# Attention spill, residual and result with one contiguous DRAM region per transfer

**Profile.** The page is one execution under the profiler, slowest core; times in us unless marked ns, Lnnn a source line. Parts: engine busy times, 40 slices in busy tenths (PEclk is TensorE's granted clock), DMA queues, the critical chain, the costliest instruction groups (busy, mean ns, idle before and its releaser), DMA issues.

```text
span 1177.0 us, 15147 instructions; the slowest of 8 cores (1154.5 to 1177.0 us)
## 1 busy us (share of the span) xinstructions
PE 920.8 (78%) x5362; PEld 508.0 (43%) x5362; DVE 781.0 (66%) x550; ACT 383.5 (33%) x995; POOL 15.3 (1%) x26
## 2 busy tenths in 40 slices
PE   3999998888888887999999986947566472657557
PEld 2455476667776663444444432413222130223222
DVE  3846079888888889666666633756474755746574
ACT  4766546666666665433333310000000000000000
POOL 0000000000000000000000000000000000000000
PEclk9999999888899998999999997978778686978779
DMA  9898749999999999999999999999999999999996
GB/s 279 278 221 216 254 144 291 325 326 315 328 314 319 315 327 312 327 331 324 336 335 340 325 334 316 303 321 326 301 341 324 323 317 324 291 333 326 305 289 226
DMA packets 54937, 358.42 MB, mean 305 GB/s; under 512 B 6512, under 2 KB 6672, under 8 KB 16592
## 3 DMA queue, kind: packets, MB, share of 16 engines
q1 hardware_dynamic: 46512, 324.03, 83.6%
q0 software_dynamic: 2992, 16.78, 6.5%
q10 hardware_dynamic: 5360, 16.65, 4.3%
HBM read 353.25 MB, written 12.58 MB: 311 GB/s over the span
## 4 chain that ended last, share of the span: by engine, by line
DMA 58%; DVE 21%; PE 12%; issue 7%; ACT 1%; DVEq 0%; SPq 0%; ACTq 0%
DMA ring_s<-ws 55%; DVE acc_s L532 14%; PE bank L304 9%; DVE Z_s L532 4%; DMA ring_s<-wl 2%; PE bank L435 1%; PE bank L279 1%; DVE nmax_s L607 1%; PE bank L503 1%; DVE lnst_s L546 1%; DMA ring_s<-x 1%; DVE Z_s L627 1%; ACT Z_s L799 0%; DVE Z_s L559 0%; ACT xnT_s L709 0%
## 5 line engine op out<-in xcount | busy, mean ns | idle before, releaser
L532 DVE SCALAR_TENSOR_TENSOR acc_s<-ring_s,gbc_s,acc_s 128x2048 f32<-128x2048 f32 (+1 forms) x194 | 443.3, 2285 | 186.8 <-DMA ring_s<-ws 177.2
L483 PE MATMUL bank<-Z_s 128*128 128x512 bf16 x992 | 237.7, 405 | 163.3 <-DVE Z_s L532 162.4
L483 PEld LDWEIGHTS bank<-Z_s 128*128 128x128 bf16 x992 | 101.2, 103 | 299.5 <-issue 197.8
L435 PE MATMUL bank<-xnT_s,Z_s 128*128 128x512 bf16 x1024 | 227.3, 385 | 2.4 <-ACT Z_s L856 2.4
L435 PEld LDWEIGHTS bank<-xnT_s,Z_s 128*128 128x128 bf16 x1024 | 101.2, 99 | 125.6 <-issue 9.0
L532 DVE SCALAR_TENSOR_TENSOR acc_s<-ring_s,gbc_s 128x2048 f32<-128x2048 f32 (+1 forms) x33 | 75.4, 2286 | 102.0 <-DMA ring_s<-ws 98.7
L856 ACT ACTIVATE Z_s<-bank,cf_s 128x512 bf16<-128x512 f32 x128 | 87.7, 687 | 129.4 <-PE bank L435 129.4
L326 PE MATMUL bank<-xnT_s,Z_s 128*128 128x208 bf16 (+3 forms) x1280 | 121.6, 254 | 0.8 <-ACT Z_s L778 0.7
L326 PEld LDWEIGHTS bank<-xnT_s,Z_s 128*128 128x128 bf16 x1280 | 116.0, 98 | 1.5 <-issue 1.2
L376 PE MATMUL bank<-Z_s,xnT_s 128*120 128x512 bf16 (+1 forms) x320 | 89.7, 438 | 11.3 <-ACT Z_s L778 11.3
L532 DVE SCALAR_TENSOR_TENSOR Z_s<-ring_s,gbc_s,acc_s 128x2048 bf16<-128x2048 f32 (+1 forms) x33 | 75.4, 2285 | 14.2 <-DMA ring_s<-ws 11.7
(11 more groups left out here) (69 smaller groups left out, 569.8 us busy)
## 6 DMA issues: line engine op xcount, KB each, us to landing
ring_s<-ws SPq DMA_DIRECT2D x275, 1024.0 KB, 10.3
ring_s<-x SPq DMA_DIRECT2D x15, 1024.0 KB, 16.3
ring_s<-wl SPq DMA_DIRECT2D x18, 512.0 KB, 6.1
Z_s<-gw SPq DMA_DIRECT2D x8, 512.0 KB, 15.5
Z_s<-ws SPq DMA_DIRECT2D x4, 1024.0 KB, 21.4
xnT_s<-yd POOLq DMA_DIRECT2D x1, 4096.0 KB, 22.8
yd<-Z_s POOLq DMA_DIRECT2D x9, 416.0 KB, 9.3
cb_s<-xoT ACTq DMA_DIRECT2D x7, 512.0 KB, 16.2
```

The source lines that it names most:

```text
L435: mm = tensor.matmul(ps, m1v[g % SLOTS][:, kt, ft * 128:(ft + 1) * 128], xnT3[:, kt, WIN + tb * 512:WIN + (tb + 1) * 512], start=(kt == 0) ...
L483: mm = tensor.matmul(ps, m2v[k % 2][:, ft, :], u[:, 16 * half + ft, tb * 512:(tb + 1) * 512], start=(half == 0 and ft == 0), stop=(half == ...
L532: vector.scalar_tensor_tensor(dst, slot(k)[:, w], gbc[:, e:e + 1], slot(k - 1)[:, w] if e == 0 else acc[:, w], op0=ALU.mult, op1=ALU.add). ...
```

**Timings so far.**

| what | value |
|---|---|
| median time | 1175.79 us (1175.05 to 1224.21) |
| the profiled execution's own time | 1178.89 us |
| its span, the slowest core | 1177.0 us |
| TensorE, VectorE, ScalarE busy | 920.8, 781.0, 383.5 us |
| DMA, all queues | 358.42 MB, mean 305 GB/s |
| share of the chain that ended last: ring loads of `ws` | 55% |
| store of a chunk to `yd`, issue to landing | 9.3 us (nine of 416 KB) |
| read back of `yd`, issue to landing | 22.8 us (4096 KB) |
| GpSimd's time to issue one store | 853 ns (median) |

**Computes.**

```python
xn = layernorm(x)                                   # x: (4, 4096, 1024)
q, k = rms_norm(xn @ wq), rms_norm(xn @ wk)         # 8 heads of 128
y = softmax(q @ k.T / sqrt(128) + alibi, window 16) @ (xn @ wv)
g = mean over tokens of (relu(xn @ gate_w1.T + gate_b1) @ gate_w2.T + gate_b2)   # 8 experts
mW1 = W1 + sum_e g[e] * TW1[e]                      # (4096, 1024), merged per sequence
mW2 = W2 + sum_e g[e] * TW2[e]                      # (1024, 4096)
out = x + y @ wo + gelu(xn @ mW1.T + mb1) @ mW2.T + mb2
```

**Change tried.**

`yd` becomes ten regions, one for each chunk, in which a partition's 8 x 208 elements lie together; the read back is ten transfers instead of one. The residual and the result become sixteen regions of 128 x 1024. The last residual load takes two regions in one transfer, and the last four stores take half of a region's columns each. The host's packing of `xoT` and unpacking of `out` follow; sizes, queues and the waits' places stay, except that TensorE waits for all ten read backs.

```diff
-    din("xoT", (8, 128, OWN))
+    din("xoT", (16, 128, 1024))
...
-    ap["yd"] = nc.dram_tensor("yd", [128, 8 * OWN], BF16, kind="Internal").ap()
-    ap["out"] = nc.dram_tensor("out", [D, OWN], F32, kind="ExternalOutput").ap()
+    ap["yd"] = nc.dram_tensor("yd", [NCH, 128, 8 * QW], BF16, kind="Internal").ap()
+    ap["out"] = nc.dram_tensor("out", [16, 128, 1024], F32, kind="ExternalOutput").ap()
...
-        sync.dma_start(out=slot(NITEM), in_=ap["xoT"][7]).then_inc(d_ring[NITEM % 4], 16)
+        sync.dma_start(out=slot(NITEM).rearrange("p (h t) -> p h t", t=1024),
+                       in_=ap["xoT"][14:16].rearrange("h p t -> p h t")).then_inc(d_ring[NITEM % 4], 16)
...
-        ydv = ap["yd"].rearrange("p (k t) -> p k t", t=OWN)
+        def spilled(i):
+            qn = chunk(i)[1]
+            return ap["yd"][i][:, 0:8 * qn].rearrange("p (k t) -> p k t", t=qn)
+
         for i in range(NCH):
-            q0, qn, _, _ = chunk(i)
+            qn = chunk(i)[1]
             gpsimd.wait_ge(a_un, UN[("Y", i, 1, 1)] + 1)
-            gpsimd.dma_start(out=ydv[:, :, q0:q0 + qn], in_=yB[i % 2][:, :, 0:qn]
-                             ).then_inc(d_yd[i % 2], 16)
+            gpsimd.dma_start(out=spilled(i), in_=yB[i % 2][:, :, 0:qn]).then_inc(d_yd[i % 2], 16)
         gpsimd.wait_ge(t_f1, 120)
         gpsimd.wait_ge(d_yd[0], 80)
         gpsimd.wait_ge(d_yd[1], 80)
-        gpsimd.dma_start(out=xnT[:, 0:8 * OWN], in_=ap["yd"]).then_inc(d_yt, 16)
+        for i in range(NCH):
+            q0, qn, _, _ = chunk(i)
+            gpsimd.dma_start(out=yT3[:, :, q0:q0 + qn], in_=spilled(i)).then_inc(d_yt, 16)
...
-                        tensor.wait_ge(d_yt, 16)
+                        tensor.wait_ge(d_yt, 16 * NCH)
...
-            scalar.dma_start(out=xo[hf], in_=ap["xoT"][0][:, hf * 1024:(hf + 1) * 1024]
+            scalar.dma_start(out=xo[hf], in_=ap["xoT"][hf]
...
-                scalar.dma_start(out=ap["out"][c * 128:(c + 1) * 128, hf * 1024:(hf + 1) * 1024],
-                                 in_=xo[hf]).then_inc(d_out[hf], 16)
+                scalar.dma_start(out=ap["out"][2 * c + hf], in_=xo[hf]).then_inc(d_out[hf], 16)
...
-                    scalar.dma_start(out=xo[hf], in_=ap["xoT"][c + 1][:, hf * 1024:(hf + 1) * 1024]
+                    scalar.dma_start(out=xo[hf], in_=ap["xoT"][2 * c + 2 + hf]
...
-            scalar.dma_start(out=ap["out"][7 * 128:8 * 128, tb * 512:(tb + 1) * 512],
+            scalar.dma_start(out=ap["out"][14 + tb // 2][:, (tb % 2) * 512:(tb % 2 + 1) * 512],
```

More of the change, by code:

```diff
@@ L974 @@
         m["xh"] = (np.zeros((WIN, D), dtype=np.float32) if t == 0 else ct(xb[OWN - WIN:OWN]))
-        m["xoT"] = ct(own.T.reshape(8, 128, OWN))
+        m["xoT"] = ct(own.T.reshape(8, 128, 2, 1024).transpose(0, 2, 1, 3).reshape(16, 128, 1024))
         m["cb"] = ct(_consts(t))
@@ L982 @@
         b, t = core // 2, core % 2
-        out[b, t * OWN:(t + 1) * OWN] = np.asarray(res.results[core]["out"]).reshape(D, OWN).T
+        o = np.asarray(res.results[core]["out"]).reshape(8, 2, 128, 1024).transpose(0, 2, 1, 3)
+        out[b, t * OWN:(t + 1) * OWN] = o.reshape(D, OWN).T
     return out
```

**Estimate beforehand.** From about 200 us the weight stream was taken to set the pace, DMA time moving the end one for one. 1175.8 - 6 (stores) + 3 (read back) - 4 (residual and result) = 1169 us, range 1157 to 1179.

**Outcome.** New time over old: 1.0187, so slower.

The changed kernel takes 1198.14 us (median of 4 runs, 1198.05 to 1219.43), the kernel before, run beside it, 1176.64 us: 1.0187 times as long, 95% interval 1.0164 to 1.021, so 21.5 us slower. Some executions of every kernel fall into a state in which the cores of one die run some per cent slower: medians are of all runs, ratios and their intervals of the undisturbed runs alone. The profiled execution took 1198.11 us, with a span of 1196.6 us on its slowest core.

The account below looks back on a forecast made before the run.

Parts of the forecast that it names:

- the read back at +3 us: Attention output's read back as ten transfers cut into 416-byte pieces on the SBUF side: charged 3 us of DMA time.
- a longer wait of TensorE is free: wo goes out some 8 us later; TensorE waits more than 15 us but idles for merges afterwards anyway: no charge.
- The stores, credited 6 us: Spill between 200 and 500 us: 128 runs of 3,328 bytes replace 1,024 pieces of 416 bytes per store; 6 us gained.
- The other thirty slices: Of forty 7.5 us slices, 200 to 500 us, those beyond the ten slow ones; said to average 329 GB/s against 298.
- Residual and result, credited 4 us: New DRAM layout for the stretch 800 to 1000 us, at 321 GB/s against 338: 4 us gained of up to 21.
- The way to slower that was named: Dips belong to the writes, not their layout, and the scattered read back holds the stream 10 us more: 1185 us.

**Why the prediction was wrong.**

**Main cause.** The kernel became 21.5 us slower because the attention output is read back by ten transfers that the queue lets out one after the other, where one transfer did it. Each has 1,024 pieces of 416 bytes on the SBUF side, and GpSimd stood still after each until the queue had room again, 62 us in total. The tile of weights `wo`, which is issued behind them, came 47 us later: TensorE waited 62 us for it, not 15, VectorE stood 48 us behind TensorE, and the weight stream ran dry. With the old spill and single read back, and the new layout of residual and result kept, the kernel took 1166.22 us, 0.991 of before. With ten read backs whose SBUF side is one run per partition, issued freely, it took 1169.69 us (0.9941); in this run and the next `wo` meets columns in another order, so the result is not the reference's. With the same ten unbroken runs, but each held until the one before had landed, it took 1193.25 us (1.0135). So the serial issue alone brings back 0.019 of the 0.028 between the new layout alone (0.991) and the whole change (1.0187).

**Why one at a time is slow.** Beside the weight loads into the ring of four buffers a transfer of 416 KB took 8.9 to 12.9 us from one issue to the next, and 4.1 to 4.5 us once these had stopped; from 744 to 757 us about 2.3 us of each such step moved data, and for about 2 us nothing moved. In 35 us of the read back its queue moved 1.39 MB, 40 GB/s, while the ring's queue moved 9.40 MB; the kernel before landed all 4 MB in 22.8 us. The Trainium skill, "DMA: Bandwidth & Descriptors", section "Queues, rings and completion order", says that each DMA engine goes round between its queues packet by packet. The traces fit this where the queue was kept filled: with the ten unbroken runs issued freely the read back's queue sent 887 packets in 40 us, the ring's queue 1,063. With the same runs one at a time it sent 262 to 1,238 in 35 us, and in the changed kernel 412 to 1,288. So with one transfer in flight the queue sent far less beside the ring; at which point of a transfer it falls behind is not shown. Packets differ in size too, about 19 KB for the single read back (4.37 MB in 229, `wo` among them) and 3.4 KB for the ten (1.39 MB in 412). But the unbroken runs had about 5 KB a packet both ways (4.37 MB in 887, 1.42 MB in 262), so size does not explain what one at a time cost.

The Trainium skill, "DMA: Bandwidth & Descriptors", section "SWDGE vs HWDGE vs iDMA", says that GpSimd writes descriptors into rings in a reserved part of SBUF. The case fits: with twice the scratch size (4096 for 2048, and three constants moved to make room) three read backs were issued at a time. GpSimd then stood still 16 to 19 us after every three, and that run took 1.0164 of before, not told apart from the whole change.

**Step that failed: the read back at +3 us.** It was charged as DMA time for small pieces, with issues of 0.85 us back to back. The issue itself did take 0.9 us; the 3 to 12 us between issues was the term left out. The price is about 32 us (1198.14 less 1166.22; the ratios give 0.028 of 1176.64 us, 33 us). The trace gives about the same: against 320 GB/s the three stretches of 20 us from 740 to 800 us, at 96, 34 and 260 GB/s, lost 14, 18 and 4 us, 36 us in all.

**Step that failed: a longer wait of TensorE is free.** The prediction had `wo` some 8 us later and charged nothing for it. TensorE does idle for merges afterwards, but the wait stands ahead of work that VectorE needs. VectorE evacuates the first block at a fixed place among its merges; it reached that place and stood still 48 us, so merges stopped, the four ring buffers stayed full and the stream ran dry from 740 us. With the wait at 31.4 us (unbroken runs issued freely) in place of 14.9 (the new layout alone) the kernel lost 3.5 us by the medians, within the intervals; with 55.4 us (one at a time) it lost 27. So a wait of about 30 us cost little, and most of the 24 us beyond it reached the end. With the `wo` matmuls moved behind the second half of the first block, VectorE resumed 8 us earlier and the time fell to 1190.43 us (1.0112).

**The stores, credited 6 us: nothing.** Packets fell from 1,264 to 832 and their share from 3.8 to 3.4% of that stage, but the stream ran at 321 GB/s from 200 to 500 us before and after, and over the eight cores the read back began at 686.5 us on average in both kernels. That as many slices were slow as there are stores was no proof that their layout was the reason. (The other thirty slices average 328 GB/s, not 329, which changes nothing.)

**Residual and result, credited 4 us: right in sign, too small.** Alone it took the time to 0.991, about 10 us. With it alone the stream from 800 to 1130 us ran at 328 to 333 GB/s on the eight cores, against 316 to 328, although transfers, sizes and rows per partition are the same. What in the DRAM tensor's layout does it is not shown; the trace has no view of the memory.

**The way to slower that was named** had the scattered read back hold the stream for 10 us by its pieces, 1185 us. The place was right, the mechanism and the size were not: the stream did not slow down beside the read back (327 to 329 GB/s from 700 to 740 us), it stopped for want of free buffers.

**Left open.** Room for all ten transfers with their pieces was not tried; twice the room already took the space of three constants. The 0.005 between the unbroken runs held one at a time (1.0135) and the whole change (1.0187) may be the pieces' own; the intervals overlap. Issued from ScalarE's queue, the ten took 59 us to issue and the kernel 1185.36 us (1.0104), but each piece became a packet of its own there, so queue and packets changed together.

**What to carry to other kernels.**

Splitting one transfer into many is priced by what can be in flight, not by the issue time of each: count how many fit in the queue at once, and give each the time that one takes beside the traffic that runs with it. Look at what is issued behind it on the same queue (`wo` here), and at which engine meets the wait at a fixed place in its program. A region that is contiguous for the store makes the read back scattered if the reader wants another order; the single read back was worth more than the tidy stores.

**What the runs showed of the hardware.**

GpSimd's queue took ten transfers of 128 runs in 5.34 us without a pause, but only one of 1,024 pieces at a time with a scratch of 2048, and three with 4096. The same pieces went about nine to a packet on GpSimd's queue (1.28 MB in 336 packets of 512 bytes or more) and singly on ScalarE's (219 and 1,491 packets under 512 bytes in 35 us), where one issue took up to 23.4 us. A transfer of 416 KB that was alone in GpSimd's queue needed 9 to 13 us beside the weight stream and 4.1 to 4.5 us without it.
